# Four graph-network layers on eight cores: dummy matmuls, whole-array graph scores, half signals, half sums and another last turn

**Profiler page.** The page is one execution under the profiler, slowest core; times in us unless marked ns, Lnnn a source line. Parts: engine busy times, 40 slices in busy tenths (PEclk is TensorE's granted clock), DMA queues, the critical chain, the costliest instruction groups (busy, mean ns, idle before and its releaser), DMA issues.

```text
span 305.4 us, 7407 instructions; the slowest of 8 cores (301.9 to 305.4 us)
## 1 busy us (share of the span) xinstructions
PE 273.7 (90%) x2492; PEld 240.2 (79%) x2492; DVE 270.7 (89%) x1011; ACT 244.8 (80%) x858; POOL 221.3 (72%) x397
## 2 busy tenths in 40 slices
PE   3799999999999999999899999999999999975461
PEld 3699889798888898989798898979898878763350
DVE  2746999899989998999899999999899988999973
ACT  1436765699969999799789997889799989997861
POOL 2995999761989989986988788966684549775320
PEclk9999999999999999999999999999999999999755
DMA  6993787200000002000000000000000000000001
GB/s 149 244 210 95 196 232 211 64 3 0 3 0 2 1 2 80 1 3 0 2 0 3 3 0 2 0 3 2 2 26 2 28 2 2 26 27 3 26 26 52
DMA packets 16741, 13.25 MB, mean 43 GB/s; under 512 B 2240, under 2 KB 16704, under 8 KB 16704
## 3 DMA queue, kind: packets, MB, share of 16 engines
q1 hardware_dynamic: 16704, 12.79, 15.8%
HBM read 11.21 MB, written 1.57 MB: 42 GB/s over the span
## 4 chain that ended last, share of the span: by engine, by line
PE 32%; POOL 28%; DVE 26%; ACT 8%; issue 3%; DMA 2%; SPq 0%; POOLq 0%; DVEq 0%; ACTq 0%
PE psum L2827 11%; PE psum L2848 8%; POOL LA L413 5%; DVE LG L1854 5%; PE psum L2902 5%; POOL prod L375 4%; DVE psum L1848 4%; DVE LA L1777 3%; POOL w_lo L345 3%; POOL x L368 3%; DVE sd L1829 2%; PE psum L2820 2%; PE psum L2898 2%; ACT LA L1051 2%; PE psum L2908 2%
## 5 line engine op out<-in xcount | busy, mean ns | idle before, releaser
L1082 ACT ACTIVATE LG<-LG,neg_max 128x128 f32<-128x128 f32 x192 | 74.4, 397 | 2.4 <-DVE neg_max L1854 2.2
L1854 DVE CUSTOM_DVE_ANT_0 LG<-psum,LG 128x128 f32<-128x128 f32 x192 | 43.6, 284 | 0.3
L1051 ACT ACTIVATE LA<-LA,neg_max 128x128 f32<-128x128 f32 x96 | 37.2, 395 | 2.2 <-DVE neg_max L1777 1.9
L1082 ACT ACTIVATION_READ_ACCUMULATOR LG<-LG,neg_max 128x1 f32 x192 | 37.6, 196 | 0.0
L1848 DVE COPY_PREDICATED_SCALAR psum<-no_edge,no_edge_score 128x512 f32 x48 | 34.1, 745 | 1.8 <-PE psum L2898 1.5
L2902 PE MATMUL psum<-idf,LG 128*128 128x128 f32 x192 | 30.5, 293 | 4.5 <-ACT LG L1082 3.6
L413 POOL TENSOR_SCALAR LA<-LA,rden 128x128 f32<-128x128 f32 x60 | 23.0, 404 | 12.4 <-DVE rden L1785 12.3
L375 POOL TENSOR_TENSOR prod<-th,vec 128x384 f32<-128x384 f32 x27 | 27.7, 1041 | 5.9 <-ACT th L1068 5.8
L2902 PEld LDWEIGHTS psum<-idf,LG 128*128 128x128 f32 x192 | 23.4, 150 | 8.3 <-ACT LG L1082 4.6
L2848 PE MATMUL psum<-hT_hi,w_hi 128*128 128x256 f32 x144 | 27.2, 299 | 1.2 <-DVE hT_lo L1767 1.2
L1074 ACT ACTIVATE LG<-psum 128x512 f32<-128x512 f32 x43 | 25.0, 595 | 3.5 <-DVE psum L1848 3.3
(11 more groups left out here) (138 smaller groups left out, 844.3 us busy)
## 6 DMA issues: line engine op xcount, KB each, us to landing
stage<-w_hg SPq DMA_DIRECT2D x8, 288.0 KB, 6.2
vec<-vecs SPq DMA_DIRECT2D x12, 192.0 KB, 7.4
stage<-w_vf SPq DMA_DIRECT2D x6, 288.0 KB, 5.1
x<-x SPq DMA_DIRECT2D x8, 192.0 KB, 5.5
out<-x SPq DMA_DIRECT2D x8, 192.0 KB, 1.9
stage<-w_qk SPq DMA_DIRECT2D x6, 192.0 KB, 5.9
LG<-w_qk SPq DMA_DIRECT2D x4, 192.0 KB, 5.2
PTG<-w_qk SPq DMA_DIRECT2D x2, 192.0 KB, 5.9
```

Source lines behind the costliest of these rows:

```text
L1051: last = act.activation(head, head, ACT.Exp, scale=-1.0, bias=neg_max[:, 0, h:h + 1], accum_out=rsum[:, h:h + 1])
L1082: last = act.activation(head, head, ACT.Exp, scale=-1.0, bias=neg_max[:, 1, a:a + 1], accum_out=den[:, a:a + 1])
L1854: last = dve.tensor_tensor_reduce(head, bank(f"z{q}", n)[:, a % 4 * N:(a % 4 + 1) * N], head, -1.0, HUGE, ALU.add, ALU.min, neg_max[:, 1, ...
```

**Old kernel.**

| what | value |
|---|---|
| median of 3 runs | 306.71 us |
| profiled execution: its own time / its span | 307.19 us / 305.4 us |
| TensorE matmul busy | 273.7 us (90%) |
| VectorE busy | 270.7 us (89%) |
| ScalarE busy | 244.8 us (80%) |
| GpSimd busy | 221.3 us (72%) |
| chain that ended last, by engine | PE 32%, POOL 28%, DVE 26%, ACT 8%, issue 3%, DMA 2% |

**Task.**

```python
# masked attention, 6 heads of 64 (layers 0 and 2)
q, k, v = _heads(h @ Wq + bq), _heads(h @ Wk + bk), _heads(h @ Wv + bv)
scores = einsum('bhqd,bhkd->bhqk', q, k) / sqrt(64)
probs = softmax(scores + where(adj, 0.0, -9e15)[:, None], axis=-1)
attention = merge_heads(einsum('bhqk,bhkd->bhqd', probs, v)) @ Wf + bf

# graph attention, 12 heads of 32 (layers 1 and 3)
hh = einsum('bnd,ade->bane', h, W)
th = tanh(hh)
attn = th @ w_src + swapaxes(th @ w_dst, 2, 3)       # per head: a column plus a row
attn = where(attn >= 0, attn, 0.2 * attn)
attn = softmax(where(~adj[:, None], -999.0, attn), axis=-1)
out = elu(merge_heads(einsum('banm,bame->bane', attn, hh) + b))
gate = sigmoid(h @ H_w.T + H_b)
graph = gate * out + (1 - gate) * h

# the stack
h = relu(layernorm(x));  x = x + attention(h, layer 0)
h = relu(layernorm(x));  x = x + graph(h, layer 1)
h = relu(layernorm(x));  x = x + attention(h, layer 2)
h = relu(layernorm(x));  x = x + graph(h, layer 3)
```

**Change tried.** Dummy matmuls on a filled tile now run before the data is there, and four more after the second transposition. The column scores (`sdT`) get one copy for each group of four heads, each filled in its own 32 partitions and zero elsewhere, and `z_ps` uses all 128 rows of the array in place of 32. Maxima and exponentials of the attention are two calls of three heads, each with its own signal. `half_sums` (13 on GpSimd, 3 on VectorE) adds the two halves of each head's score products, and `g_sd` reduces 16 elements in place of 32. In the last turn the exponentials don't accumulate; VectorE sums the rows. The last subtraction of h is folded into the residual beside the chain (`t_gate`, `x_less`, `mixed_last`). VectorE's `p_norm` is six calls. The order of all lists and all bank numbers are new, and steps have moved between engines: 11 query and key evictions from ScalarE to VectorE, 5 `gpt_copy` the other way, both first `m_h` on VectorE.

```diff
-        sdT = sb("sdT", [ROWS, 2, N], BF16)
-        sdR = sb("sdR", [ROWS, 2, 4, N], BF16)
+        sdT = sb("sdT", [128, 2, QUADS, N], BF16)
+        sdR = sb("sdR", [128, 2, 4, N], BF16)
...
+            def half_sums(n):
+                halves = prod[:].rearrange("p k (a two e) -> p (k a) two e", a=GH, two=2)
+                pool.tensor_tensor(halves[:, :, 0, :], halves[:, :, 0, :], halves[:, :, 1, :], ALU.add).then_inc(s["g_half_POOL"], 1)
...
+            def x_less(n):
+                pool.tensor_tensor(x1[:, n % B, :], x1[:, n % B, :], hM[:, 0, :], ALU.subtract).then_inc(s["x_less"], 1)
...
-            def s_exp(n):
-                for h in range(MH):
+            def s_exp(k, n):
+                for h in range(KC * k, KC * k + KC):
...
             def g_sdT(n):
-                act.activation(sdT[:, n % 2, :], part_rows(n)[:, 0, :], ACT.Copy).then_inc(s["g_sdT"], 1)
+                for q in range(QUADS):
+                    rows = slice(q * GROUP, (q + 1) * GROUP)
+                    last = act.activation(sdT[rows, n % 2, q, :], part_rows(n)[rows, 0, :], ACT.Copy)
+                last.then_inc(s["g_sdT_ACT"], 1)
...
+            def z_exp_alone(q, n):
+                for a in range(4 * q, 4 * q + 4):
+                    head = LG[:, a * N:(a + 1) * N]
+                    last = act.activation(head, head, ACT.Exp, scale=-1.0, bias=neg_max[:, 1, a:a + 1])
+                last.then_inc(s["zq_exp"], 1)
...
+            def fill_dummy():
+                dve.memset(y[:, 0:N], 1.0).then_inc(s["dummy"], 1)
+
+            def zero_pads():
+                dve.memset(sdT[:], 0.0)
+                dve.memset(sdR[ROWS:128], 0.0)
...
+            def s_max(k, n):
+                for i in range(KC * k, KC * k + KC):
...
             def g_sd(n):
-                dve.tensor_reduce(sd[:, n % 4, :].rearrange("p (q k a) -> p k q a", q=QUADS, k=2),
-                                  prod[:].rearrange("p k (q a e) -> p k q a e", q=QUADS, a=4), AX.X, ALU.add).then_inc(s["g_sd"], 1)
+                halves = prod[:].rearrange("p k (q a two e) -> p k q a two e", q=QUADS, a=4, two=2)
+                dve.tensor_reduce(sd[:, n % 4, :].rearrange("p (q k a) -> p k q a", q=QUADS, k=2), halves[:, :, :, :, 0, :], AX.X, ALU.add).then_inc(s["g_sd"], 1)
...
+            def z_row_sums(q, n):
+                dve.tensor_reduce(den[:, 4 * q:4 * q + 4], quad(LG, q).rearrange("p (a n) -> p a n", a=4), AX.X, ALU.add).then_inc(s["zq_sum"], 1)
...
+            def t_gate(n):
+                dve.scalar_tensor_tensor(hM[:, 0, :], hG[:, n % HELD, :], 1.0, gate[:, n % GATES, :], ALU.add, ALU.mult).then_inc(s["t_gate"], 1)
+
+            def mixed_last(n):
+                dve.tensor_tensor(ey[:], ey[:], gate[:, n % GATES, :], ALU.mult).then_inc(s["mixed_last"], 1)
...
-            z_small(1, 15)
-            dve.wait_ge(s["z_small_DVE"], 5)
-            z_max(1, 15)
...
             elu_plus(15)
             dve.wait_ge(s["w"], 16)
-            less_h(15)
-            dve.wait_ge(s["d_DVE"], 3)
-            mixed(15)
-            dve.wait_ge(s["mixed"], 16)
+            mixed_last(15)
+            dve.wait_ge(s["x_less"], 1)
+            dve.wait_ge(s["mixed_last"], 1)
             mix_in(15)
...
             def warm(n):
-                for _ in range(12):
-                    last = pe.transpose(bank("warm", 0)[:, 0:128], idf[:], idf[:])
-                last
+                for _ in range(14):
+                    last = pe.matmul(bank("warm", 0)[:, 0:N], y[:, 0:N], y[:, 0:N], start=True, stop=True)
+                last.then_inc(s["warm"], 1)
...
+            def warm_again(n):
+                for _ in range(4):
+                    last = pe.matmul(bank("warm1", 0)[:, 0:N], y[:, 0:N], y[:, 0:N], start=True, stop=True)
+                last.then_inc(s["warm1"], 1)
...
             def z_ps(q, n):
-                rows = slice(q * GROUP, (q + 1) * GROUP)
-                pe.matmul(bank(f"z{q}", n), sdT[rows, n % 2, :], sdR[rows, n % 2, :, :].rearrange("p a n -> p (a n)"), start=True, stop=True).then_inc(s["z_ps"], 1)
+                pe.matmul(bank(f"z{q}", n), sdT[:, n % 2, q, :], sdR[:, n % 2, :, :].rearrange("p a n -> p (a n)"), start=True, stop=True).then_inc(s["zf_ps"], 1)
...
+            pe.wait_ge(s["dummy"], 1)
+            warm(0)
+            pe.wait_ge(s["warm"], 1)
             pe.wait_ge(ident_in, 16)
-            warm(0)
             pe.wait_ge(s["m_h_DVE"], 1)
             m_hT(0)
-            pe.wait_ge(s["m_h_POOL"], 1)
+            pe.wait_ge(s["m_h_DVE"], 2)
             m_hT(1)
+            pe.wait_ge(s["m_hT"], 2)
+            warm_again(0)
```

More of the change, by code:

```diff
@@ L202, in graph_stack @@
[L202 to L205, removed]
@@ L425, in _ @@
             m_rstd(0)
-            pool.wait_ge(s["m_var_DVE"], 2)
+            setup_sd3(0)
+            pool.wait_ge(s["m_mv"], 2)
+            m_var(1)
+            pool.wait_ge(s["m_var_POOL"], 1)
             m_rstd(1)
[L428 to L432, removed]
+            pool.wait_ge(w_in["q3"], 16)
+            round_weights("q3", 0)
+            pool.wait_ge(s["hi_POOL"], 1)
+            rest_weights("q3", 0)
+            pool.wait_ge(s["hi_ACT"], 1)
+            rest_weights("q5", 0)
+            pool.wait_ge(w_in["q1"], 16)
+            round_weights("q1", 0)
             pool.wait_ge(w_in["q0"], 16)
             round_weights("q0", 0)
[L435 to L438, removed]
+            pool.wait_ge(cols_in, 16)
+            q_bias(0)
+            pool.wait_ge(w_in["q4"], 16)
+            round_weights("q4", 0)
+            pool.wait_ge(s["hi_ACT"], 2)
+            rest_weights("q2", 0)
             pool.wait_ge(w_in["v1"], 16)
@@ L475, in _ @@
             pool.wait_ge(vec_in[0][1], 16)
             b_plus(0)
-            bias_mask(2)
+            pool.wait_ge(s["m_mv"], 6)
+            m_var(5)
+            pool.wait_ge(s["hi_ACT"], 5)
+            rest_weights("h0", 0)
+            pool.wait_ge(s["m_var_DVE"], 4)
+            m_rstd(4)
+            pool.wait_ge(s["m_var_POOL"], 2)
+            m_rstd(5)
+            pool.wait_ge(vec_in[0][0], 16)
+            xb(0)
+            pool.wait_ge(s["m_mv"], 7)
+            m_var(6)
             pool.wait_ge(s["m_rstd"], 5)
@@ L479, in _ @@
             m_shift(4)
+            pool.wait_ge(s["g_var_DVE"], 1)
+            g_rstd(0)
+            m_shift(5)
+            xb(1)
+            pool.wait_ge(s["m_var_POOL"], 3)
+            m_rstd(6)
+            pool.wait_ge(s["m_shift_POOL"], 4)
+            m_h(5)
+            pool.wait_ge(s["m_var_DVE"], 5)
+            m_rstd(7)
             pool.wait_ge(w_in["q3"], 32)
             round_weights("q3", 1)
-            pool.wait_ge(s["m_mv"], 6)
-            m_var(5)
-            pool.wait_ge(s["m_var_POOL"], 3)
@@ L828, in _ @@
-            mask_edges(9)
+            g_sigmoid(7)
+            pool.wait_ge(s["g_rest2_DVE"], 2)
+            g_sd3(8)
+            mix_in(6)
+            xb(13)
+            mask_edges(9)
+            xf(8)
+            pool.wait_ge(s["p_rden"], 12)
+            p_norm(11)
+            pool.wait_ge(s["g_th"], 10)
+            g_prod(1, 9)
+            g_prod(0, 9)
+            pool.wait_ge(s["g_prod_POOL"], 15)
+            half_sums(9)
+            bias_mask(12)
             pool.wait_ge(s["g_gate"], 9)
@@ L846, in _ @@
-            xb(14)
+            bias_mask(13)
+            m_var(14)
             pool.wait_ge(s["g_sd"], 10)
             g_hi3(9)
-            pool.wait_ge(s["g_hi3_POOL"], 9)
+            pool.wait_ge(s["m_var_POOL"], 9)
+            m_rstd(14)
+            pool.wait_ge(s["g_hi3_POOL"], 8)
             g_rest1(9)
+            pool.wait_ge(s["g_rest1_POOL"], 8)
+            g_mid3(9)
+            m_shift(14)
+            pool.wait_ge(s["g_rest2_DVE"], 3)
+            g_sd3(9)
+            pool.wait_ge(s["m_shift_POOL"], 12)
@@ L864, in _ @@
+            g_var(11)
+            xb(14)
+            pool.wait_ge(s["m_mv"], 16)
+            m_var(15)
+            xf(9)
+            pool.wait_ge(s["g_var_POOL"], 7)
+            g_rstd(11)
+            pool.wait_ge(s["g_h"], 11)
+            xf(10)
+            pool.wait_ge(s["g_rstd"], 12)
+            g_shift(11)
             m_rstd(15)
@@ L988, in _ @@
             g_shift(15)
-            pool.wait_ge(s["g_gate"], 14)
-            g_sigmoid(13)
-            pool.wait_ge(s["g_h"], 16)
-            xf(15)
+            pool.wait_ge(s["g_th"], 15)
+            g_prod(1, 14)
+            pool.wait_ge(s["g_prod_POOL"], 23)
+            pool.wait_ge(s["g_prod_DVE"], 7)
+            half_sums(14)
+            pool.wait_ge(s["g_sd"], 15)
+            g_hi3(14)
+            g_sigmoid(11)
+            pool.wait_ge(s["g_rest2_DVE"], 6)
+            g_sd3(14)
@@ L1450, in _ @@
             z_exp(2, 7)
-            act.wait_ge(s["s_max"], 11)
-            s_exp(10)
+            act.wait_ge(s["pv_norm"], 7)
+            y_exp(6)
+            act.wait_ge(s["s_max"], 21)
+            s_exp(1, 10)
```

(303 more changed lines are left out.)

3131 lines of the change are left out of this document (1476 added, 1655 removed), and 43 rows, old and new, of the table BANKS.

**After the run.** Slower: a run takes 4.6% more time than it did.

The changed kernel takes 320.69 us (median of 4 runs, 319.66 to 321.53) against 306.57 us before (median of 4 runs, 306.24 to 307.38): ratio 1.0455, 95% interval [1.0418, 1.0492]. It is 14.1 us slower.

What follows compares the result with a forecast made beforehand. TensorE, busy 245.4 of 254 us, was taken to bound the middle, and a chain of single steps the last 28 us. Tail and start gave 3.1 us, with the middle's 0.6 us 3.7 us: 303.0 us, range 298.5 to 308.0.

Steps and rivals of the forecast that it cites:

- That TensorE already fills most waits in the middle: Between 24 and 278 us: TensorE is busy 245.4 of 254 us, so at most 8.6 idle us can come back.
- The scores over the whole array: Graph-score products in the middle: a whole-array product streams the same 512 columns, counted as neutral.
- the whole middle: Between 24 and 278 us: 0.6 us gained, with half sums relieving VectorE and eleven evictions moving onto it.
- The strongest way to the slower side: Three column-score copies and half-sum latency make TensorE wait 0.4 us more per graph: 6.4 us, 309.4 us; slower had chance 0.15.
- The dummies: At the start: dummy matmuls before data is there, counted as nothing because the granted clock is already full.
- The half sums: In the middle: half sums on GpSimd relieve VectorE's 0.95 us reduction by about half, sixteen times.
- The tail and the start: The last 28 us, a chain of single steps, and the start: together 3.1 us less.
- the small-score step: In the last 28 us: VectorE's 0.61 us step moves to ScalarE, 0.6 us less.
- the accumulator reads: In the last quad: four reads of 196 ns each go, 0.8 us less at most.
- The subtraction at the end: At the kernel's end: the 0.57 us subtraction goes, 0.6 us less.
- the last graph's products and sums: Last graph: one product per engine (1.2 us), half sum about 1.2 us, reduction about 0.5 us; 0.4 us less.
- the normalization on VectorE: At the start: GpSimd's 1.27 us normalization moves to VectorE at about 0.6 us, 0.7 us less.

**Why the prediction was wrong.**

**The main cause was not in the sum at all.** The prediction priced the half sums, the scores, the last turn and the start, and passed over one rewritten step: VectorE's normalization of the attention as six calls in place of one broadcast call. With that one call put back, and all else of the change kept, the kernel took 307.42 us in place of 320.69, beside 307.01 us for the kernel before. Eight normalizations took 21.5 us of VectorE in six calls each and 8.3 us in one. TensorE waited 10.6 us for them with six calls and 0.9 us with one; between the slowest cores of the two kernels it was idle for 9.3 us more and, at a lower mean clock, busy for 4.6 us more with the same matmuls. In the kernel before, the six calls alone cost 3.15 us (310.16 us): the rest of the change puts two more normalizations on VectorE and sets what each call meets.

**What the calls meet.** A call of 128x128 takes 0.27 us alone, and a series of six that met nothing wide took 1.26 us against 0.95 us for one wide call. But in these traces VectorE and GpSimd hold each other up: each of the 15 calls that took over 0.5 us lay beside a GpSimd instruction of half a microsecond or more, up to 1.5 us for one call. The two engines alternated: a call, a whole wide GpSimd instruction, a call. Beside GpSimd instructions of 128x1 elements calls stayed at 0.27 us. One wide call pays for such a meeting once at most (seven of eight took 0.95 to 0.99 us, one 1.64 us), and GpSimd waits in its place; of six, five were long in the worst case. With the six calls as the same kind of instruction as the single one (two tensors, one broadcast) the kernel took 321.50 us, so the number of calls decides. That it is the wide GpSimd instructions that stretch the calls is read from the overlap; no run moved them.

The Trainium skill, "SBUF — State Buffer", section "Who interferes with whom", says that the two engines share a port pair which one of them holds for its whole instruction, and that a product of two SBUF operands on VectorE contends with GpSimd's reads as well. The trace agrees: a call of 0.27 us became 1.50 us, with one tensor as input and with two.

**That TensorE already fills most waits in the middle failed as a step.** The middle was forecast to gain 0.6 us, because TensorE was busy 245.4 of 254 us there; nothing in the sum let it lose. That was its share in the old timing. A normalization of 4.4 us at 30 us and another of 4.9 us at 53 us stand ahead of a transposition in TensorE's fixed order, and TensorE was busy 25.3 of the 32 us from 28 to 60 us, where it had been 31.3. It waited 10.6 us for normalizations in all, 0.2 us before. The granted clock was 0.84 to 0.95 in that stretch and 1.00 on all cores once the single call was back. The loss between 28 and 60 us is thus larger than the waits themselves.

**The scores over the whole array were not neutral for TensorE.** They were counted as nothing, because a product has the same 512 columns. One product is indeed as long (0.39 us with the single call, 0.40 us before). But before, products on different 32 rows of the array ran side by side, their starts 3 to 6 ns apart, and the 48 of them took 10.7 us of TensorE; over the whole array they follow one another at 215 ns or more and took 15.2 us. The 4.5 us are more than the 0.6 us that the whole middle was to gain. How much of them reached the kernel's time is open: no run had the old products in the new order.

**The strongest way to the slower side was the wrong one.** It came to 309.4 us, above the 308.0 us where the stated range ended, and the time still lay 11 us beyond it. The prediction feared the three copies of the column scores and the added half sum, with 6.4 us. Both stay in the kernel that takes 307.42 us, where the whole rest of the change comes to 0.4 us net, no difference that the runs can tell from zero.

**The dummies: the size held, the reason only in part.** They were counted as nothing, because the clock at the start was already full. With one in each place in place of 14 and 4 the kernel took 321.58 us, no shorter; the low clock after 28 us stayed (0.86). But the full clock was that of the profiled core: on four of the eight cores of the kernel before it was 0.84 to 0.95 between 12 and 28 us. Without the six calls the dummies were not tested.

**The half sums did on VectorE what was said.** The reduction fell from 0.94 to 0.54 us on average, sixteen times. With the single normalization call VectorE was nevertheless busy 280.0 us against 270.7 before, as other steps moved to it. No run tells what the half sums alone are worth.

**The tail and the start were mis-sized.** Of 3.1 us forecast for both, what the trace of the kernel with the single call shows from the last graph's scores to the end is 0.64 us, where 2.0 us were counted. Up to the last copy of transposed exponentials on ScalarE it is 0.78 us (8.77 us in place of 9.55), where 1.4 us were counted for the small-score step and the accumulator reads; from there to the end 0.14 us is lost (7.63 us in place of 7.49), where 0.6 us gained was counted. The subtraction at the end did leave the chain (0.57 us), but the step before it grew from 0.57 to 1.28 us beside a GpSimd subtraction that the change put there. The earlier steps of the last graph came sooner, and twelve transpositions in place of eight stood ahead of its scores, 2.56 us in place of 1.71, so that these started at 286.03 us as against 286.06: of the 0.7 us counted for the start, the 0.6 us for the middle and the 0.4 us for the last graph's products and sums, 0.03 us came. At the start the normalization on VectorE did take 0.49 us in place of GpSimd's 1.27, and four dummy matmuls then stood behind the second transposition for 2.08 us. In all, between the slowest cores of the two profiled runs 0.7 us was left of the 3.7 us forecast. Outside the cores' spans the kernel with the single call spent 1.9 to 3.3 us a run against 1.8 to 1.9 us before, which ate that too; what fills that time is open.

**What to carry to other kernels.**

Before a VectorE step on SBUF data is cut into several calls, look at what GpSimd runs beside it: each cut is one more chance to wait for a whole wide GpSimd instruction, and six short calls cost up to 4.9 us where one wide call cost 0.95 to 1.64 us. There was nothing to gain either: undisturbed, six calls took 1.26 us. The same goes for work moved to GpSimd "beside the chain": in the last turn a GpSimd subtraction of 0.99 us lay over a VectorE step of the chain, and that step took 1.28 us in place of 0.57. Products that use few rows of the array can run side by side on different rows; before they are widened to all rows, compare the busy time of the group with the sum of its durations (10.7 us against 48 times 0.40 us here). And a high busy share of TensorE does not protect from a longer step ahead of it in a fixed order: price every step that the diff rewrites, also those that the title of the change doesn't name.

**What had not been expected of the hardware.**

Score products on different 32 rows of the array started 3 to 6 ns apart and shared their time; over 128 rows they took it one after the other, 15.2 us of TensorE in place of 10.7 for 48 products. The short calls and the wide GpSimd instructions took turns, so that the delay of a series of calls is a sum over its calls: 4.37 us for six calls beside GpSimd instructions of 1.4, 1.4, 0.67 and 0.51 us. And the granted clock fell to 0.84 to 0.95 between 28 and 60 us after waits of TensorE of 3.0 and 3.7 us, with or without dummy matmuls at the start, which made a wait dearer than its own length. With six calls in the kernel before, where the waits for them were 1.7 us at most, it stayed at 1.00 in that stretch. These are observations and no bound: the changed kernel's clock also fell for some 3 us at 256 us, and there TensorE had been idle for 1.7 us at a time at most. And one wide call, once begun, held GpSimd up in its turn: a step of 128x1 elements took 0.85 us in place of 0.26 to 0.30.
